# Attention normalising moved from VectorE to GpSimd, negated maxima kept in PSUM, score contraction over 128 rows

## The edit

The normalising multiplication goes from VectorE's program to GpSimd's, with two buffers for each of its inputs; it stands behind the odd half block of a block, and takes the block two before it. The negated maxima are written to PSUM in place of SBUF. The stacks are zeroed on GpSimd below their 48 rows (and over them, before they are loaded), and the score matmuls contract over all 128 rows. The loads of the stacks wait for the zeroing.

```diff
--- before.py
+++ after.py
@@ -162,7 +162,6 @@
 
         v_win = [sb(f"v_win{u}", [P, 2, UNIT_BLOCKS // 2, HEADS * VC], bf16) for u in range(2)]
         mx = [sb(f"mx{p}", [P, HALF_ROWS], f32) for p in range(2)]
-        nm_f = sb("nm_f", [HALF_ROWS, BLK // 2], f32)
         nm = [sb(f"nm{p}", [P, BLK // 2], bf16) for p in range(2)]
 
         prob = sil + hid[0:2]
@@ -170,8 +169,8 @@
                       for at in (4 * SEQ, 6 * SEQ))
         o_t, z_t = (work[:, n * SEQ:(n + 1) * SEQ] for n in range(2))
         y_out = work[:, 2 * SEQ:3 * SEQ].rearrange("p (t d) -> p t d", d=D)
-        o_sum = sb("o_sum", [P, HEADS, HD], f32)
-        o_rec = sb("o_rec", [P, HEADS], f32)
+        o_sum = [sb(f"o_sum{p}", [P, HEADS, HD], f32) for p in range(2)]
+        o_rec = [sb(f"o_rec{p}", [P, HEADS], f32) for p in range(2)]
         o_norm = [sb(f"o_norm{p}", [P, D], f32) for p in range(2)]
 
         bank = [ctx.enter_context(nc.psum_tensor(f"bank{n}", [P, SEQ], f32)) for n in range(8)]
@@ -181,6 +180,7 @@
         FIRST_BANKS, FIRST_LOGITS = [ps_m, ps_g[0], ps_g[1], ps_u[1]], ps_c[0]
 
         ps_s, ps_pv, ps_o, ps_mx = bank[0:SBANKS], bank[4:6], bank[6], bank[7]
+        nm_f = ps_mx[0:HALF_ROWS, 2 * P:2 * P + BLK // 2]
 
 
         x_in = [sem(f"x_in{b}") for b in range(BATCH)]
@@ -189,7 +189,7 @@
         const_ok, pool_step, dve_step, const_in = (sem(n) for n in ("const_ok", "pool_step", "dve_step", "const_in"))
         stats_ok, aggr_ok, std_ok, rstd_ok, xn_ok, centred_ok = (sem(n) for n in
             ("stats_ok", "aggr_ok", "std_ok", "rstd_ok", "xn_ok", "centred_ok"))
-        var_ok, power_ok = sem("var_ok"), sem("power_ok")
+        var_ok, power_ok, zero_ok = sem("var_ok"), sem("power_ok"), sem("zero_ok")
         identb_ok, erow_ok, wt_ok, wt_hi_ok, wt_split = (sem(n) for n in ("identb_ok", "erow_ok", "wt_ok", "wt_hi_ok", "wt_split"))
         gk_hi_ok, gk_split = sem("gk_hi_ok"), sem("gk_split")
         stage_hi, stage_lo = sem("stage_hi"), sem("stage_lo")
@@ -366,12 +366,13 @@
             sp.wait_ge(const_in, 16 * 2 * BATCH)
             for n, count in enumerate(WRITES):
                 sp.wait_ge(scr_out[n], 16 * count)
+            sp.wait_ge(zero_ok, 2)
             load_stack(0, 0, None)
             for u in range(2):
                 load_values(0, u, None)
             for b in (BATCH - 2, BATCH - 1):
                 parts_out(b)
-            sp.wait_ge(up_ok, ALL_CHUNKS)
+            sp.wait_ge(zero_ok, 3)
             load_stack(0, 1, None)
             for n, count in enumerate(WRITES):
                 sp.wait_ge(scr_out[n], 16 * count * BATCH)
@@ -460,6 +461,11 @@
                     rows_of_halves(f // 2)
                 if b == 3 and f == 0:
                     window_masks()
+                if b == 4 and f == 0:
+                    then(nc.gpsimd.memset(k_stack[0].rearrange("r h t -> r (h t)").bitcast(f32), 0.0))
+                if b == 4 and f in (4, 8):
+                    pool.wait_ge(c3_ok, len(ROUTE_GROUPS))
+                    nc.gpsimd.memset(q_stack[f // 8][:, :, :].rearrange("r h t -> r (h t)").bitcast(f32), 0.0).then_inc(zero_ok, 1)
 
             def part3(n, b):
                 pool.wait_ge(part2_ok[n], b + 1)
@@ -513,17 +519,34 @@
                     parts_of(c - 1)
                 pass2_constants(c)
             low_part(ALL_CHUNKS - 1, ALL_CHUNKS - 1)
+            pool.wait_ge(up_ok, ALL_CHUNKS)
+            nc.gpsimd.memset(k_stack[1].rearrange("r h t -> r (h t)").bitcast(f32), 0.0).then_inc(zero_ok, 1)
 
 
             def half_block(n, k):
                 pool.wait_ge(phi_ok, n + 1)
                 wait(pool, pv_ok, n - PBUFS + 1)
                 nc.gpsimd.tensor_tensor(p_lo[k], prob[k][:, :], p_hi[k], ALU.subtract).then_inc(plo_ok, 1)
-            for k in range(PBUFS):
-                half_block(k, k)
-            with pool.Fori(1, BATCH * HB // PBUFS) as i:
+            def normalise(j, p):
+                pool.wait_ge(osum_ok, j + 1)
+                pool.wait_ge(orec_ok, j + 1)
+                wait(pool, ot_ok, j - 1)
+                nc.gpsimd.tensor_tensor(o_norm[p][:, :].rearrange("p (h a d) -> p a h d", h=2, d=HD),
+                                        o_sum[p][:, :, :].rearrange("p (a h) d -> p a h d", h=2),
+                                        o_rec[p][:, :].rearrange("p (a h) -> p a h", h=2).unsqueeze(3).to_broadcast([P, HEADS // 2, 2, HD]),
+                                        ALU.mult).then_inc(onorm_ok, 1)
+
+            def two_blocks(i, first=False):
                 for k in range(PBUFS):
                     half_block(i * PBUFS + k, k)
+                    if k % HALVES and not first:
+                        normalise((i - 1) * 2 + k // HALVES, k // HALVES)
+            two_blocks(0, first=True)
+            two_blocks(1)
+            with pool.Fori(2, BATCH * HB // PBUFS) as i:
+                two_blocks(i)
+            for p in range(2):
+                normalise(BATCH * BLOCKS - 2 + p, p)
 
 
         @block.scalar
@@ -967,24 +990,15 @@
                                         ALU.subtract).then_inc(nm_ok, 1)
 
             def denominator(j, p):
-                wait(dve, onorm_ok, j)
+                wait(dve, onorm_ok, j - 1)
                 dve.wait_ge(pv_ok, HALVES * (j + 1))
                 o = ps_pv[p][:, 0:HEADS * VC].rearrange("p (h c) -> p h c", c=VC)
-                nc.vector.reciprocal(o_rec[:, :], o[:, :, VC - 1]).then_inc(orec_ok, 1)
+                nc.vector.reciprocal(o_rec[p][:, :], o[:, :, VC - 1]).then_inc(orec_ok, 1)
 
             def value_sum(j, p):
                 o = ps_pv[p][:, 0:HEADS * VC].rearrange("p (h c) -> p h c", c=VC)
-                nc.vector.tensor_reduce(o_sum[:, :, :], o[:, :, 0:PARTS * HD].rearrange("p h (n d) -> p h d n", n=PARTS),
+                nc.vector.tensor_reduce(o_sum[p][:, :, :], o[:, :, 0:PARTS * HD].rearrange("p h (n d) -> p h d n", n=PARTS),
                                         AX.X, ALU.add).then_inc(osum_ok, 1)
-
-            def normalise(j, p):
-                dve.wait_ge(osum_ok, j + 1)
-                dve.wait_ge(orec_ok, j + 1)
-                wait(dve, ot_ok, j - 1)
-                nc.vector.tensor_tensor(o_norm[p][:, :].rearrange("p (h a d) -> p a h d", h=2, d=HD),
-                                        o_sum[:, :, :].rearrange("p (a h) d -> p a h d", h=2),
-                                        o_rec[:, :].rearrange("p (a h) -> p a h", h=2).unsqueeze(3).to_broadcast([P, HEADS // 2, 2, HD]),
-                                        ALU.mult).then_inc(onorm_ok, 1)
 
             def gated(b, t):
                 cols = slice(t * P, (t + 1) * P)
@@ -1010,8 +1024,6 @@
                     value_sum(m, p)
                 if not tail:
                     minus_max(j)
-                if rows:
-                    normalise(m, p)
                 if not tail:
                     max_high(j, k)
                 if not (first and k < OUT_LAG) and not (tail and k >= OUT_LAG):
@@ -1196,8 +1208,8 @@
                     mask = mask_first if k == 0 else mask_t
                     mm(dst[:, :], mask[:, :], ident_q[:, :, :].rearrange("r h q -> r (h q)"), start=True, stop=True)
                     for pos, head in enumerate(heads(h)):
-                        last = mm(dst[:, pos * BLK:(pos + 1) * BLK], k_stack[u][0:ROWS, head, at:at + 2 * BLK],
-                                  q_stack[u][0:ROWS, head, at:at + BLK], start=False, stop=True, skip_group_check=True)
+                        last = mm(dst[:, pos * BLK:(pos + 1) * BLK], k_stack[u][:, head, at:at + 2 * BLK],
+                                  q_stack[u][:, head, at:at + BLK], start=False, stop=True, skip_group_check=True)
                     last.then_inc(score_ok, 1)
 
             def max_transpose(j, k):
```

## The computation

```python
def _L0_attn_ref(x, Wq, Wk, Wv, Wo):
    ...
    q = (x @ Wq.T).reshape(B, S, H, hd).transpose(0, 2, 1, 3)
    ...
    scores = jnp.einsum('bhsd,bhswd->bhsw', q, kw) / hd ** 0.5
    scores = jnp.where(valid[None, None, :, :], scores, -jnp.inf)
    attn = jax.nn.softmax(scores, axis=-1)
    out = jnp.einsum('bhsw,bhswd->bhsd', attn, vw)
    out = out.transpose(0, 2, 1, 3).reshape(B, S, D)
    return out @ Wo.T
...
xn = _layernorm(x, axis=-1)
s = _L0_attn_ref(xn, L0_attn_Wq, L0_attn_Wk, L0_attn_Wv, L0_attn_Wo)
g = _silu(_L0_ffn_ref(xn, ...))
x = x + s * g
```

## Baseline

| | before |
|---|---|
| time, median of 3 runs | 456.84 us (456.21 to 458.84) |
| the profiled execution's own time | 460.98 us |
| its span in the trace | 459.3 us |
| TensorE busy | 416.4 us (91%) |
| VectorE busy | 357.6 us (78%) |
| ScalarE busy | 294.0 us (64%) |
| GpSimd busy | 301.0 us (66%) |
| mean granted TensorE clock | 0.958 |

### Profiler output for the unedited kernel

One profiled execution on the slowest core, in us unless ns is written; L12 is line 12 of the kernel. 1 busy time (PEld: TensorE's weight loads), 2 busy tenths in 40 slices (PEclk: granted clock), 3 DMA queues, 4 the chain that ended last, 5 costly groups with the idle time before them and its releaser, 6 DMA issues.

```text
span 459.3 us, 15538 instructions
## 1 busy us (share of the span) xinstructions
PE 416.4 (91%) x5465; PEld 328.8 (72%) x5528; DVE 357.6 (78%) x929; ACT 294.0 (64%) x622; POOL 301.0 (66%) x282
## 2 busy tenths in 40 slices
PE   7987999998889999999997898799899989998984
PEld 6864777776667777777775677677777777777772
DVE  6597666579898655665657689799999999999993
ACT  3514465554546566666757477688887888787883
POOL 3205978796956766666664466577777777777773
PEclk9698999999999999999999589899999999999996
DMA  8730222202223624459539257175655657473500
GB/s 197 200 71 0 70 77 69 67 20 61 68 71 94 196 75 140 137 159 241 152 103 183 42 108 138 49 146 103 124 109 105 120 120 127 101 144 80 95 11 18
DMA packets 57312, 48.08 MB, mean 105 GB/s; under 512 B 14400, under 2 KB 53696, under 8 KB 55744
## 3 DMA queue, kind: packets, MB, share of 16 engines
q1 hardware_dynamic: 57280, 47.68, 45.0%
HBM read 24.85 MB, written 22.81 MB: 104 GB/s over the span
## 4 chain that ended last, share of the span: by engine, by line
PE 69%; DVE 10%; POOL 7%; issue 7%; DMA 2%; ACT 2%; SPq 1%; POOLq 1%; ACTq 0%; DVEq 0%
PE bank L1213 10%; PE bank L1199 10%; PE bank L1040 9%; PE bank L1042 9%; PE bank L1041 9%; PE bank L1197 4%; PE bank L1231 4%; POOL h_lo L489 3%; PE bank L1232 3%; PE bank L1242 2%; PE bank L1139 2%; DMA q_stack<-q_scr 2%; POOL head_row L438 1%; PE bank L1206 1%; PE bank L1237 1%
## 5 line engine op out<-in xcount | busy, mean ns | idle before, releaser
L489 POOL TENSOR_TENSOR h_lo<-hid,h_hi 128x512 fp32r<-128x512 f32 x72 | 93.7, 1305 | 49.3 <-ACT h_hi L634 46.3
L521 POOL TENSOR_TENSOR work<-sil,work 128x512 f16<-128x512 f32 x64 | 72.8, 1158 | 32.6 <-ACT work L669 32.6
L521 POOL TENSOR_TENSOR work<-hid,work 128x512 f16<-128x512 f32 x64 | 72.8, 1158 | 32.3 <-ACT work L669 31.8
L949 DVE TRANSPOSE_TENSOR_REDUCE mx<-bank 128x16 f32<-128x512 f32 x128 | 84.5, 697 | 8.0 <-PE bank L1199 4.8
L905 DVE TENSOR_TENSOR sil<-sil,bank 128x512 f32<-128x512 f32 x64 | 43.9, 686 | 49.1 <-PE bank L1042 38.5
L629 ACT ACTIVATE sil<-bank 128x512 f32<-128x512 f32 x72 | 42.9, 596 | 43.7 <-PE bank L1042 43.0
L1213 PE MATMUL bank<-nm,head_row 128*128 128x32 bf16 x2048 | 61.3, 177 | 0.1
L1213 PEld LDWEIGHTS bank<-nm,head_row 128*128 128x128 bf16 x2048 | 56.1, 96 | 0.3 <-DVE nm L966 0.2
L634 ACT CAST h_hi<-hid 128x512 fp32r<-128x512 f32 x72 | 44.2, 613 | 17.0 <-DVE hid L908 16.9
L662 ACT ACTIVATE hid<-bank 128x512 f32<-128x512 f32 x64 | 34.7, 595 | 23.3 <-PE bank L1213 19.2
L908 DVE TENSOR_TENSOR hid<-sil,bank 128x512 f32<-128x512 f32 x64 | 44.0, 687 | 3.4 <-PE bank L1139 1.2
(11 more groups left out here) (208 smaller groups left out, 1068.6 us busy)
## 6 DMA issues: line engine op xcount, KB each, us to landing
v_win<-v_scr SPq DMA_DIRECT2D x16, 400.0 KB, 3.2
q_stack<-q_scr SPq DMA_DIRECT2D x16, 384.0 KB, 7.4
k_stack<-k_scr SPq DMA_DIRECT2D x8, 480.0 KB, 5.8
shared<-k_scr SPq DMA_DIRECT2D x8, 480.0 KB, 5.7
v_scr<-v_tok SPq DMA_DIRECT2D x8, 400.0 KB, 2.5
q_scr<-qk_part SPq DMA_DIRECT2D x16, 192.0 KB, 2.4
x_all<-in_L_attn_x SPq DMA_DIRECT2D x8, 256.0 KB, 3.6
q_scr<-qk_part SPq DMA_DIRECT2D x16, 128.0 KB, 2.3
```

What stands on the lines that cost most here:

```text
L489: nc.gpsimd.tensor_tensor(h_lo[h][:, :], hid[h][:, :], h_hi[h][:, :].bitcast(f32), ALU.subtract).then_inc(hlo_ok, 1)
L521: nc.gpsimd.tensor_tensor(p_lo[k], prob[k][:, :], p_hi[k], ALU.subtract).then_inc(plo_ok, 1)
L949: nc.vector.tensor_reduce(mx[k % 2][:, h * 2 * POS:(h + 1) * 2 * POS], ps_s[(k * HALVES + h) % SBANKS][:, :].rearrange("p (n q) -> p n q", ...
```

## On the chip

The kernel now needs 16.1% more time.

The changed kernel takes 532.27 us (median of 4 runs, 530.08 to 532.84) against 457.84 us before (456.21 to 460.90, 4 runs). The ratio is 1.161, with a 95% interval of 1.153 to 1.168. The profiled execution took 530.08 us, and its span is 528.4 us.

What follows compares the result with a forecast made beforehand. A ring through GpSimd, TensorE and ScalarE was to bound each attention block at 4.4 us against 3.05; 1.35 us more over some 60 blocks is 81 us, plus perhaps 2 us zeroing: 540 us, between 518 and 560.

Steps and rivals of the forecast that it cites:

- a ring of dependent work: In the attention: half blocks, normalising, transpose, copy and cast wait on each other in turn, so each block costs 4.4 us.
- The order of the blocks: GpSimd normalises block j-3 behind block j-1's half blocks (end 365.83 us); TensorE transposed it at 364.71: over a microsecond late.
- The length of the ring: Attention block: copy to cast 0.45 us, to half blocks 0.77, half blocks 2.27, multiplication about 0.4, transpose and releases; together 4.4.
- transpose and releases: Part of the attention block's ring: TensorE's transpose 0.27 us, and an estimated 0.23 us for the releases around it.
- The sum: Whole kernel: 1.35 us more a block over some 60 blocks, 81 us, plus perhaps 2 us for zeroing.
- the block before: Attention block of the unchanged kernel: 3.05 us between starts of GpSimd's half blocks, bound by VectorE, busy 24.14 of 25 us.
- The zeroing: First stage: zeroing the stacks on GpSimd adds perhaps 2 us.
- No gain from the rest: In the attention, VectorE's relief (0.49 us of normalising) and the wider score loads bring nothing.
- The prediction's other outcome: Block order wrong by one, normalised rows in time: block about 2.85 us, set by GpSimd, kernel about 444 us; faster 4%.

## Review

### Why the prediction was right

The forecast was 540 us: slower than before, because each block would have to go round a ring of dependent work. The kernel took 532.27 us, against 457.84 us before, and the ring is there.

**The main cause.** The normalising of a block's output stands in GpSimd's fixed order behind the half blocks of the block two later, and TensorE wants it before those half blocks are done. So GpSimd's half blocks, the normalising, TensorE's transpose, ScalarE's copy and ScalarE's cast form a ring that every block goes round once: 4.34 us in the mean, 4.36 us in a block read link by link at 405 us, where VectorE had set 3.05 us. Four runs show it. With the normalising of the block one before the half blocks in place of two before, all else kept, the ring spans two blocks and the kernel took 442.41 us, against 532.27 us; so it is neither GpSimd's load nor GpSimd's speed at the multiplication. With the copy put behind the cast, which cuts this ring and leaves a longer one over two blocks, it took 489.91 us. With the copy done twice, 0.43 us more on an engine that idled 1.06 us in the mean ahead of it, it took 556.67 us, and the mean block grew from 4.34 to 4.78 us. With the normalising alone put back on VectorE it took 449.24 us, so the other parts of the change are not the loss.

**The order of the blocks.** The prediction read from the timeline that the half blocks of block j-1 ended 1.1 us after the transpose of block j-3 that would have to wait for them. The changed kernel's TensorE idles 70.8 us for GpSimd's normalising, 1.1 us for each of the 64 blocks: the order was read rightly.

The Trainium skill, on the page "TensorE: Matmul & The Clock Gate", section "Architectural detail: the array is 16× 32×32, not 1× 128×128", says that only TensorE may take work out of order (weight loads ahead of running matmuls) and that ScalarE, VectorE and GpSimd work strictly first in, first out. By that rule a late copy holds the cast behind it, and the trace agrees: ScalarE's exponentials ended at 406.51 us, the only other thing that the cast waits for, TensorE's values product of two blocks earlier, was done by 405 us, and the cast started at 408.38 us, behind the copy.

**The length of the ring.** Forecast 4.4 us, measured 4.34 us in the mean and 4.36 us in the block at 405 us. The multiplication was put at 0.4 us and takes 0.405 us on average; transpose and releases were put at 0.50 us, and the copy starts 0.49 us after the normalising ends.

**The sum.** The forecast was 83 us more (1.35 us for each of some 60 blocks, and 2 us for the zeroing), measured 74.4 us by the medians and 69.1 us between the two profiled executions. The profiled pair shows where the rest is. From the first to the last transpose it is 197.9 us before (256.2 to 454.1) and 267.6 us after (255.7 to 523.3), 69.7 us more, or 1.11 us a block and not 1.35. The term that was mis-sized most is the block before. I took 3.05 us from one undisturbed block, but the mean over the first 61 of the 63 intervals is 3.17 us, as the first blocks of the attention and the first block of every sequence took longer; that is 7 us. In the changed kernel these blocks are hardly longer than the others: the ring's mean over the same intervals is 4.34 us against the 4.4 us forecast, another 3 to 4 us. The last two intervals, where the ring has ended, are 1.4 us shorter than before.

**The zeroing.** The 2 us put on the first stage for zeroing the stacks on GpSimd didn't come: the first transpose of normalised rows starts at 255.7 us after and 256.2 us before. The memsets are there (1.8 us for each of two, 2.2 us for each of the other two), but GpSimd had room for them: from 60 to 250 us it is busy 139.6 of 190 us with them and 131.7 us before, while TensorE is busy 183.3 us in the one and 183.4 us in the other.

**No gain from the rest.** The prediction gave VectorE's relief and the wider scores nothing, as both would lie in the idle time that the ring makes. The length of the ring is made up of other work, which fits that, but no run took them out of the changed kernel. Without the ring of one block the change does bring something: with the normalising on VectorE and the other parts kept the kernel took 449.24 us, and with the normalising on GpSimd for the block one before its half blocks 442.41 us, against 458.05 us before. The prediction's other outcome, 444 us if the normalised rows came in time, is close to the latter.

### What to carry to other kernels

When work moves to another engine, its length matters less than its place in that engine's order: ask which block's work stands ahead of it there, and whether its consumer wants the result before that work is done. Then follow the chain on until it comes back to the engine; if it returns within one block, a block can't take less than its whole length, however idle each member looks. The two buffers that each input of the multiplication had here didn't help; letting the chain span two blocks did. A cheap test is to lengthen a member that has idle time: if the kernel grows by the full amount, that member is on the path that sets the time, and following its waits shows whether the path is a ring.

### What the runs showed of the hardware

**Weight loads of 48 rows started late behind a matmul of 128 rows.** Before each half block of scores TensorE multiplies a mask of 128 rows into the bank. In the kernel before, the weight loads of the 48-row scores start only 0.32 us after the mask's own load (timeline, weight loads and matmuls of TensorE):

```profile
362.68 0.10 PEld L1197 LDWEIGHTS bank<-ident_q,mask_t 128*128 128x128 bf16 x1
362.68 0.39 PE L1197 MATMUL bank<-ident_q,mask_t 128*128 128x512 bf16 x1
...
363.00 0.29 PEld L1199 LDWEIGHTS bank<-q_stack,shared 48*128 48x128 bf16 x8 [0.23 <-issue]
```

With 128 rows, in the kernel with the normalising back on VectorE, the first of the eight starts 0.03 us after the mask's own load, beside the mask's matmul; the other seven follow from 362.54 us, with the scores:

```profile
362.30 0.10 PEld L1206 LDWEIGHTS bank<-ident_q,mask_t 128*128 128x128 bf16 x1
362.32 0.38 PE L1206 MATMUL bank<-ident_q,mask_t 128*128 128x512 bf16 x1
362.33 0.49 PEld L1208 LDWEIGHTS bank<-q_stack,shared 128*128 128x128 bf16 x8
```

The scores of the second half start 0.65 us after those of the first with 48 rows (362.35 and 363.00 us) and 0.45 us with 128 (362.09 and 362.54 us), though one load takes 95 ns in the one and 98 ns in the other. The Trainium skill, on the page "TensorE: Matmul & The Clock Gate", section "Step-by-step: what each phase is for", says that the number of rows doesn't matter for the time of a load, and that a load is pulled ahead of a running matmul when their row groups don't conflict or when it goes to the background buffer. The first agrees with the 95 and 98 ns. On the second the starts show that the load of 128 rows went ahead here and that of 48 rows did not. No run had the wide scores alone, so what they give to the kernel's time stays open.

**VectorE's multiplication ended only after GpSimd's half block.** VectorE's normalising took 490 ns in the mean before and 392 ns with the other parts of the change alone, over the stretch from 300 to 430 us. It is the same operation: where no half block of GpSimd ran beside it for more than 0.11 us, it took 0.27 us in both kernels. Where one did, in 37 of 42 cases in the kernel before and 39 of 44 in the other, it ended 0.14 to 0.15 us after that half block. One case of each kernel, the kernel before first:

```profile
360.51 2.27 POOL L521 TENSOR_TENSOR work<-sil,work 128x512 f16<-128x512 f32 x2 [0.79 <-ACT work L669]
362.44 0.49 DVE L984 TENSOR_TENSOR o_norm<-o_sum,o_rec 128x128 f32<-128x128 f32 x1
```

```profile
360.37 2.28 POOL L529 TENSOR_TENSOR work<-sil,work 128x512 f16<-128x512 f32 x2 [0.66 <-PE bank L1241]
362.37 0.42 DVE L993 TENSOR_TENSOR o_norm<-o_sum,o_rec 128x128 f32<-128x128 f32 x1
```

The half blocks end at 362.78 and 362.65 us, the multiplications at 362.93 and 362.79 us. So the length depends on how the multiplication falls against GpSimd's work, and some 0.2 us a block of what VectorE seemed to spend on it before was this wait. On GpSimd the multiplication stands behind the half blocks and took 0.40 to 0.42 us in all 64 blocks.

**The clock.** In the stretch from 385 to 435 us of the changed kernel the mean granted clock was 0.90, with TensorE busy 36.0 of 50 us; in the kernel before it was 1.00 from 340 to 365 us, with TensorE busy 22.86 of 25 us. So TensorE spent part of that stretch at the lower of its two levels (1.2 and 2.4 GHz). It costs the ring little: of its members only the transpose runs on TensorE, 0.33 and 0.40 us in two successive blocks at 405 us where it had been 0.27 us in the kernel before.
